# Gathering with the selection held in TensorE, and turning rows in two row groups, in a fused graph-attention and routed-FFN kernel

## The chip, the cores and the metric

The kernel runs on one core of one Trainium2 chip. The metric is the device time of one execution in microseconds (us), on that core. Before the change the median of three runs is 1848.0 us (1847.97 to 1849.69). TensorE (PE in the rows) does the matrix products, VectorE (DVE) and ScalarE (ACT) work on vectors and read PSUM, GpSimd (POOL) works on SBUF alone, SyncE (SP) starts the transfers.

## The reference, cut to what matters

128 graphs of 64 nodes with 384 features each. Two residual blocks: graph attention with 12 heads under an adjacency mask, and a block that routes, for every graph, 10 of 64 tokens through attention and the others through a pooled mixing, with a feed-forward net (384 to 1536 to 384) on top.

```python
y = layernorm(x)                                    # first norm
p = softmax(where(adj > 0, q(y) @ k(y).T / sqrt(32) + beta * adj, -9e15))
x1 = x + p @ v(y)                                   # per graph, 12 heads
nh = layernorm(layernorm(x1))                       # second norm
score = sigmoid(nh @ Wr + br)                       # one number per token
chosen = the 10 tokens of the graph with the lowest score
pooled = sum(score / sum(score) * nh)               # per graph
att = softmax(q2(nh[chosen]) @ k2(nh).T / sqrt(32)) @ v2(nh) @ Wo + bo
mix = (nh + score * pooled) @ Wm + bm
h = layernorm(x1) + where(chosen, att, mix)
n2 = layernorm(h)                                   # third norm
out = h + gelu(n2 @ W1 + bf1) @ W2 + bf2
```

## The kernel before, in words

The 8192 tokens go in 16 groups of 512, and a group is four tiles of 128 tokens; a tile holds two graphs, one in partitions 0 to 63 and one in 64 to 127. Group 0 and group 15 are written out, groups 1 to 14 are one loop body. All engines run their own list of instructions, in the order in which the code is written, and wait on semaphores; no scheduler changes that order. Weights stay in SBUF, split into a high and a low f16 half, so that each product is three f16 matmuls (`product`, its matmul is L1263).

TensorE's list weaves two groups together: beside the attention of group g stands the feed-forward net of group g-1. Its first layer is cut into 12 pieces (`feed1`, 9 matmuls of 512 columns), its second layer into 24 (`feed2`, 6 matmuls of 384 columns, L1329). The tables FILL1 and FILL say how many of these pieces stand at each place of the list; the places are those where TensorE would otherwise wait for VectorE or ScalarE.

Four kinds of steps in that list matter here, all with f32 operands:

- The first norm's rows `y` and the third norm's rows `n2` are turned so that features lie in the partitions (`turn`, L1271): three transposes of 128x128 for each of four tiles, so 12 a group for each norm. ScalarE copies a turned tile out of PSUM as the high half (`transposed`, L655), VectorE takes the low half (`low`, L921).
- The attention probabilities of a tile are turned by six transposes of 128x128, two heads each (`turn_probs`, L1438). `weigh` (L1453) multiplies them with the values, graph by graph, each graph into its own 64 columns of the array. ScalarE's L703 and VectorE's L994 make the two halves in between.
- The gather (L1521). VectorE builds Z, a selection matrix with 20 columns that pick the chosen tokens of a tile's two graphs and 2 columns for the pooled mean. For each of three feature chunks and four tiles the tokens `nh` (128x128) are loaded into the array and the 22 columns of Z are streamed through: the result comes out with features in the partitions, as the query product needs it.
- `turn_nh` turns the second norm's rows as `turn` does; the change leaves it alone.

A transpose is a matmul whose stationary side is the data and whose moving side is the identity. In the profile's names, `psum<-const,space_p` reads: moving `const`, stationary `space_p`.

A part of the list after the gather is used below: `gat_hi` and `gat_lo` (ScalarE L764, VectorE L1107), the query product (80 columns), scores of the chosen tokens (L1544), a softmax on VectorE and ScalarE that ends in L1170, eight transposes of it (L1588), its halves (L788, L1184) and the product with the values (L1597). Two feed2 pieces stand ahead of L1597 and three ahead of L1588 (FILL[10]).

Of the kernel before, what the change touches and what calls it, by code (L numbers as in the profile page):

```python
# [11 lines left out]
P = 128  # L12
# [35 lines left out]
def gnn_ffn_kernel(nc, x, adj, w, consts, out, groups=GROUPS):  # L48
    ctx = ExitStack()
    with ctx:  # L50
# [101 lines left out]
        unchosen = sb("unchosen", [P, TILES])  # L152
        Z = sb("Z", [P, TILES, ZT])
        Y = sb("Y", [P, TILES * YW + YM], F16)
# [80 lines left out]
        def ctx_head(buf, i):  # L235
# [7 lines left out]

        T1_BANK, V_BANK, K_BANK, Q_BANK = [1, 2, 4, 5], [0, 3, 4, 5], [1, 5, 0], [3, 2, 4]
        S_BANK = 2
        PT_BANK, PV_BANK, T2_BANK, V2_BANK, K2_BANK = [0, 2, 0, 2], [4, 5, 4, 5], [4, 0, 1, 5], [3, 2, 4, 5], [0, 1, 3]
        BC_BANK, GP_BANK, YT_BANK, Q2_BANK, PW_BANK, S2_BANK = 2, 4, 5, 1, 0, 2
        PT2_BANK, CX_BANK, O_BANK, MIX_BANK, SC_BANK, T3_BANK = 4, 0, 3, [3, 4, 5, 0], [0, 3, 1, 2], [0, 3, 2, 4]
        gp_all = psum[:, GP_BANK, 0:KC * TILES * ZT].rearrange("p (c t k) -> p c t k", t=TILES, k=ZT)
        gp_gathered, gp_pooled = gp_all[:, :, :, 0:2 * TOPK], gp_all[:, :, :, 2 * TOPK:ZT]  # L250
# [6 lines left out]
        POOL_SETUP = 6  # L257
        ROWS_IN = 16 * 5
# [8 lines left out]
            x1_ready stats2 norm2 hid_ready nh_ready t2_ps nT_hi nT_lo v2_ps v2_hi v2_lo  # L267
            k2_ps k2_hi k2_lo diag_set bc_ps z_set gp_ps y_set yt_ps YT_set
            gat_hi gat_lo pool_hi pool_lo q2_ps q2_set qB_hi qB_lo pw_ps R_lo_set R_hi s2_ps
# [214 lines left out]
        def _(pl):  # L484
# [6 lines left out]
            pl.memset(Y[:, :], 0.0).then_inc(s["setup_pool"], 1)  # L491
            pl.memset(minus_half[:, :], -0.5).then_inc(s["setup_pool"], 1)
            pl.wait_ge(s["setup_pool"], POOL_SETUP - 1)

# [121 lines left out]
        def _(act):  # L616
# [35 lines left out]
            def transposed(dst, t, o, ready, g, signal):  # L652

                act.wait_ge(ready, count(g, TILES, t + 1))
                act.copy(dst[0][:, :, t, :], bank(o, width=D).rearrange("p (c n) -> p c n", c=KC)).then_inc(signal, 1)  # L655

            def v_high(g, t):
                act.wait_ge(s["v_ps"], count(g, TILES, t + 1))
                act.copy(v_stage[:, 0, t, :].rearrange("p (a w) -> p a w", w=VW)[:, :, 0:HD],
                         bank(V_BANK[t], width=D).rearrange("p (a d) -> p a d", d=HD)).then_inc(s["v_hi"], 1)  # L660

            def first_steps():
                make_y(0)
                high(KC)
                for t in range(TILES):
                    transposed(space_t_tiles, t, T1_BANK[t], s["t1_ps"], 0, s["yT_hi"])
                high(KC)
                for t in range(TILES):
                    v_high(0, t)
                    if t < KC:  # L670
                        high(1)

            def both(g, feed, more):
# [126 lines left out]
                if more:  # L800
                    for t in range(TILES):
                        transposed(space_t_tiles, t, T1_BANK[t], s["t1_ps"], g + 1, s["yT_hi"])
                for t in range(TILES):
# [5 lines left out]
                for t in range(TILES):  # L809
                    transposed(n2T, t, T3_BANK[t], s["t3_ps"], g, s["n2T_hi"])  # L810
                if first:
# [12 lines left out]
        def _(dve):  # L824
# [93 lines left out]
            def low(dst, t, o, ready, g, signal):  # L918
# [3 lines left out]
                                  dst[0][:, :, t, :], ALU.subtract).then_inc(signal, 1)  # L922

            def y_stats(g, t):
                dve.wait_ge(s["x_in"], count(g, 16, 16))
                stats(t, xin[:, t, :], norm1, s["stats1"])
# [13 lines left out]
            def first_steps():  # L940
                for t in range(TILES):
                    y_stats(0, t)
                lows(KC)
                for t in range(TILES):
                    low(space_t_tiles, t, T1_BANK[t], s["yT_hi"], 0, s["yT_lo"])
                lows(KC)
                prepare_vectors()
                finish_mask(0)
                for t in range(TILES):
                    v_low(0, t)  # L950
                    if t < KC:
                        lows(1)

            def both(g, feed, more):
# [111 lines left out]
                if first:  # L1066
                    dve.wait_ge(s["same_set"], 4)
                for t in range(TILES):
                    last = dve.tensor_scalar(diag[:, t, :], ident2[:, :], score[:, t:t + 1], None, ALU.mult)
# [154 lines left out]
                def y_low(t):  # L1224
                    if more:
                        low(space_t_tiles, t, T1_BANK[t], s["yT_hi"], g + 1, s["yT_lo"])

# [15 lines left out]
                for t in range(TILES):  # L1243
                    low(n2T, t, T3_BANK[t], s["n2T_hi"], g, s["n2T_lo"])
                if first:
# [9 lines left out]
        def _(pe):  # L1255
# [61 lines left out]
            def feed2(f, t, part):  # L1317
# [14 lines left out]
                if part == PARTS - 1:  # L1332
                    last.then_inc(s["f2_ps"], 1)

            def front_turns(g):

                for t in range(TILES):
                    if t >= 2 and not (isinstance(g, int) and g == 0):
                        pe.wait_ge(s["mix_read"], count(g - 1, TILES, t))
                    turn(y, t, T1_BANK[t], s["y_ready"], g, s["t1_ps"])  # L1340
# [41 lines left out]
            def body(g, feed, more):  # L1382
# [48 lines left out]

                def turn_probs(t):
                    pe.wait_ge(s["p_exp"], count(g, TILES, t + 1))
                    if t == 1:
                        pe.wait_ge(s["s_read"], count(g, TILES, TILES))
                    for a in range(PAIRS):
                        o = psum[:, PT_BANK[t] + a // 3, (a % 3) * P:(a % 3) * P + P]
                        last = pe.transpose(o, space_p[:, (t * PAIRS + a) * P:(t * PAIRS + a + 1) * P], ident)  # L1438
                    last.then_inc(s["pt_ps"], 1)

                def weigh(t):
# [5 lines left out]
                    for a in range(PAIRS):  # L1447
                        for n, (i, j) in enumerate(((0, 0), (0, 1), (1, 0))):
                            for b in range(2):
                                o = psum[b * NODES:(b + 1) * NODES, PV_BANK[t], a * 2 * VW:(a + 1) * 2 * VW]  # L1450
                                col = slice(a * P + b * NODES, a * P + (b + 1) * NODES)
                                rhs = vB[:, t % 2, j, b, :].rearrange("p (e k) -> p e k", e=2)[:, :, a * VW:(a + 1) * VW]
                                last = pe.matmul(o, pT[t % 2][i][:, col], rhs, start=(n == 0), stop=(n == 2))  # L1453
# [22 lines left out]
                also(FFN_O, FFN_K)  # L1476
                fill1(FILL1[TILES])
                fill(FILL[0])
                turn_probs(0)
# [37 lines left out]
                pe.wait_ge(s["z_set"], count(g, 1, 1))  # L1517
                for c in range(KC):
                    for t in range(TILES):
# [103 lines left out]
                fill(FILL[17])  # L1623
                for t in range(TILES):
                    if more and t != 2:
                        pe.wait_ge(s["v_lo"], count(g + 1, TILES, min(t + 1, 3)))
                    if t == 2:
                        pe.wait_ge(s["h_ready"], count(g, TILES, TILES))
                    turn(n2, t, T3_BANK[t], s["n2_ready"], g, s["t3_ps"])
                needs(FFN_2 - 1)  # L1630
# [57 lines left out]
```

## Time and profile before

| what | value |
|---|---|
| median of the runs | 1848.0 us |
| the profiled execution, its own time | 1844.54 us |
| its span, from first to last instruction | 1842.6 us |
| TensorE busy | 1785.5 us (97%) |
| VectorE, ScalarE, GpSimd busy | 60%, 50%, 39% |
| mean granted TensorE clock | 0.983 |

Busy time of TensorE counts pipelined matmuls with modelled ends: a row of 0.33 us can start 0.16 us after the one before. So what a step costs is read from where the next one starts, not from its own length.

### The profile page before, as it was taken

The page shows a single profiled execution, that of the slowest core. Times are in us where ns is not written, and L with a number is a line of the kernel's source. Part 1 is how long each engine was busy: PE and PEld are TensorE (multiplying, and loading weights), DVE is VectorE, ACT ScalarE, POOL GpSimd, SP SyncE. Part 2 cuts the span into 40 slices and gives each one's busy share as a digit, 9 for nine tenths or more (in the row PEclk, how much of TensorE's full clock was granted, in tenths as well). Part 3 has the DMA queues.
Part 4 walks back from the last instruction along what each step waited for, and adds up shares of the span by engine and source line. Part 5 has one row for each costly group of instructions (what it writes and reads, how often), then busy time and mean ns, then how long its engine had stood idle before and what let it go on. Part 6 is the DMA issues. An engine that isn't in the chain of part 4 may idle for free.

```text
span 1842.6 us, 46129 instructions
## 1 busy us (share of the span) xinstructions
PE 1785.5 (97%) x18257; PEld 1079.8 (59%) x18257; DVE 1110.0 (60%) x3191; ACT 919.6 (50%) x1665; POOL 727.1 (39%) x991
## 2 busy tenths in 40 slices
PE   6789999999999999999999999999999999999989
PEld 3565655656566565655656565565655656565554
DVE  6765664747656574765747556574765747466450
ACT  4546455454554546355454555545455454545533
POOL 2234344434343433443444433443444344434422
PEclk9779999999999999999999999999999999999999
DMA  5210101001010100101001010100101001010000
GB/s 177 69 39 11 39 20 35 20 14 34 16 39 20 34 10 16 39 20 34 24 11 34 16 39 20 34 15 13 36 20 36 23 11 34 16 39 19 15 14 18
DMA packets 70796, 54.03 MB, mean 29 GB/s; under 512 B 47418, under 2 KB 70548, under 8 KB 70548
## 3 DMA queue, kind: packets, MB, share of 16 engines
q1 hardware_dynamic: 70548, 50.60, 9.7%
q8 instruction: 171, 2.80, 0.6%
q14 instruction: 77, 0.63, 0.1%
HBM read 25.01 MB, written 12.58 MB: 20 GB/s over the span
## 4 chain that ended last, share of the span: by engine, by line
PE 86%; DVE 9%; POOL 2%; issue 2%; ACT 0%; DMA 0%; DVEq 0%; POOLq 0%; SPq 0%; ACTq 0%
PE psum L1263 47%; PE psum L1329 16%; PE psum L1555 5%; PE psum L1521 3%; PE psum L1271 2%; PE psum L1428 2%; PE psum L1453 2%; PE psum L1438 2%; PE psum L1544 2%; POOL x L562 2%; PE psum L1597 1%; DVE x L1005 1%; DVE space_u L994 1%; PE psum L1300 1%; DVE scratch L1080 1%
## 5 line engine op out<-in xcount | busy, mean ns | idle before, releaser
L508 POOL TENSOR_TENSOR hT_lo<-space_g,hT_hi 128x512 f16<-128x512 f32 x192 | 222.2, 1157 | 361.1 <-ACT hT_hi L643 361.1
L1263 PE MATMUL psum<-space_n,w_hi 128*128 128x512 f16 x1152 | 344.6, 381 | 1.6 <-DVE space_n L921 1.6
L500 POOL TENSOR_TENSOR rstd<-ve,minus_half 128x1 f32<-128x1 f32 (+1 forms) x192 | 116.8, 608 | 382.4 <-DVE neg_mean L909 380.5
L1329 PE MATMUL psum<-w_hi,hT_lo 128*128 128x384 f16 x768 | 250.8, 327 | 0.0
L1329 PE MATMUL psum<-w_hi,hT_hi 128*128 128x384 f16 x768 | 250.6, 326 | 0.0
L1329 PE MATMUL psum<-w_lo,hT_hi 128*128 128x384 f16 x768 | 250.5, 326 | 0.0
L1263 PE MATMUL psum<-space_n,w_lo 128*128 128x512 f16 x576 | 218.8, 380 | 0.0
L642 ACT ACTIVATE space_g<-psum,vecs 128x512 f32<-128x512 f32 x192 | 132.1, 688 | 170.6 <-PE psum L1263 170.2
L1263 PEld LDWEIGHTS psum<-space_n,w_hi 128*128 128x128 f16 x1152 | 107.4, 98 | 127.8 <-issue 3.7
L994 DVE TENSOR_TENSOR space_u<-psum,space_u 128x768 f16<-128x768 f32 x64 | 60.8, 951 | 157.9 <-ACT space_u L703 157.9
L985 DVE TENSOR_TENSOR space_p<-psum,mask 128x768 f32<-128x768 f32 x64 | 61.3, 958 | 126.0 <-PE psum L1428 126.0
L1263 PE MATMUL psum<-w_v_hi,space_t_hi 128*128 128x384 f16 (+1 forms) x384 | 127.4, 332 | 4.8 <-DVE space_t_lo L921 4.4
L643 ACT ACTIVATE hT_hi<-psum,vecs 128x512 f16<-128x512 f32 x192 | 130.6, 680 | 0.0
L1263 PE MATMUL psum<-w_v_hi,space_t_lo 128*128 128x384 f16 (+1 forms) x384 | 126.6, 330 | 0.0
L1263 PE MATMUL psum<-w_v_lo,space_t_hi 128*128 128x384 f16 (+1 forms) x384 | 126.5, 329 | 0.0
L562 POOL TENSOR_TENSOR x<-x,xin 128x384 f32<-128x384 f32 x64 | 63.9, 998 | 147.8 <-DVE x L1005 147.8
L1263 PE MATMUL psum<-space_t_hi,w_qk_hi 128*128 128x512 f16 x288 | 109.2, 379 | 0.1
L1263 PE MATMUL psum<-space_t_lo,w_qk_hi 128*128 128x512 f16 x288 | 109.2, 379 | 0.0
L1263 PE MATMUL psum<-space_t_hi,w_qk_lo 128*128 128x512 f16 x288 | 109.2, 379 | 0.0
L1329 PEld LDWEIGHTS psum<-w_hi,hT_lo 128*128 128x128 f16 x768 | 75.1, 98 | 49.8
L1329 PEld LDWEIGHTS psum<-w_hi,hT_hi 128*128 128x128 f16 x768 | 76.3, 99 | 44.8
L1329 PEld LDWEIGHTS psum<-w_lo,hT_hi 128*128 128x128 f16 x768 | 75.1, 98 | 45.3
(247 smaller groups left out, 4094.1 us busy)
## 6 DMA issues: line engine op xcount, KB each, us to landing
vB<-space_v SPq DMA_DIRECT2D x256, 49.5 KB, 2.0
xin<-x_dram SPq DMA_DIRECT2D x16, 768.0 KB, 4.8
out_dram<-resid SPq DMA_DIRECT2D x64, 192.0 KB, 1.9
hT_hi<-L_ffn_W_dram SPq DMA_DIRECT2D x4, 576.0 KB, 4.0
adj_in<-adj_dram SPq DMA_DIRECT2D x16, 128.0 KB, 4.6
hT_lo<-L_ffn_W_dram SPq DMA_DIRECT2D x3, 576.0 KB, 3.9
hT_hi<-L_gnn_Wv_dram SPq DMA_DIRECT2D x1, 576.0 KB, 5.9
hT_hi<-L_gnn_Wk_dram SPq DMA_DIRECT2D x1, 576.0 KB, 7.0
```

Source lines behind the costliest of these rows:

```text
L500: steps.done(pl.tensor_tensor(rstd[:, t, :], ve[:, t, :], minus_half[:, 0:n], ALU.pow))
L508: pl.tensor_tensor(hT[1][:, m, :], gel[m % 2][:, :], hT[0][:, m, :], ALU.subtract)\
L562: pl.tensor_tensor(x1[:, t, :], att[:, t, :], xin[:, t, :], ALU.add).then_inc(s["x1_ready"], 1)
L642: act.activation(gel[m % 2], bank(6 + m % 2), ACT.Gelu, bias=bf1[:, m:m + 1])
L643: act.activation(hT[0][:, m, :], bank(6 + m % 2), ACT.Gelu, bias=bf1[:, m:m + 1])\
L985: dve.tensor_tensor(by_bank, sc, allowed, ALU.add).then_inc(s["s_read"], 1)
L994: dve.tensor_tensor(pT[t % 2][1].rearrange("p (b n) -> p b n", b=2), banks(PT_BANK[t], 2)[:, :, 0:D], pT[t % 2][0].rearrange("p (b n) -> p ...
L1263: last = pe.matmul(o, lhs(k, a), rhs(k, b), start=(n == 0), stop=(n == total_ - 1))
L1271: last = pe.transpose(bank(o)[:, c * P:(c + 1) * P], src[:, t, c * P:(c + 1) * P], ident)
L1329: last = pe.matmul(bank(6 + t % 2, width=D), hT[a][:, m, t * P:(t + 1) * P], w_2[b][:, m, :], start=(n == 0), stop=(n == 3 * HC - 1))
L1521: last = pe.matmul(bank(GP_BANK)[:, o:o + ZT], nh[:, t, c * P:(c + 1) * P], Z[:, t, :], start=True, stop=True)
L1555: last = pe.matmul(bank(MIX_BANK[t], width=D), nT[a][:, c, tok], w_m[b][:, c, :], start=(n == 0), stop=(n == 3 * KC - 1))
```

## The change

It touches three kinds of steps.

1. Turning `y`, `n2` and the probabilities. Instead of one transpose with all 128 rows and an identity of 128 columns there are two, one for each graph: rows 0 to 63 and rows 64 to 127, each with 64 rows and 64 columns of identity, into two different PSUM banks. For `y` and `n2` two tiles are turned together (`turn_pair`): 12 such transposes, then one signal for both tiles. Inside the loop a small f16 matmul of 2 columns stands ahead of each pair. ScalarE and VectorE copy as many elements as before, by bank and not by tile (`turned_pair`, `low_pair`), and what waited for one tile now waits for its pair.
2. The gather. Z is padded to 32 columns and becomes the stationary side; `nh` (384 columns) is streamed. Four matmuls, one for each tile, write to partitions 0, 32, 64 and 96. Since features now lie along the row, ScalarE copies the result to SBUF (`rows`) and three transposes of 128x128 turn it.
3. The tables and waits. One feed2 piece goes from ahead of L1588 to between the gather and its new transposes (FILL[10] from 3 to 2, FILL[18] = 1). The wait for the last read of the scores is moved ahead of the first feed2 pieces.

```diff
-        FILL = [4, 2, 1, 3, 2, 1, 0, 1, 1, 2, 3, 2, 1, 0, 0, 0, 1, 0]
+        FILL = [4, 2, 1, 3, 2, 1, 0, 1, 1, 2, 2, 2, 1, 0, 0, 0, 1, 0, 1]
...
+            def turned_half(u, o):
+                return bank(o[u // 2][u % 2], width=D).rearrange("p (n c q) -> p c n q", n=2, c=KC)
+            def half_pair(dst, u):
+                b = u % 2
+                return dst[:, :, u // 2 * 2:u // 2 * 2 + 2, b * NODES:(b + 1) * NODES]
...
+            def turned_pair(dst, u, o, ready, g, signal):
+                act.wait_ge(ready, count(g, TILES, 2 * (u // 2) + 2))
+                act.copy(half_pair(dst[0], u), turned_half(u, o)).then_inc(signal, 1)
...
+                act.copy(rows[:, :], bank(GP_BANK, width=D)).then_inc(s["rows_set"], 1)
+                act.wait_ge(s["gt_ps"], count(g, 1, 1))
...
+            def turn_pair(src, t, o, ready, g, signal):
+                pe.wait_ge(ready, count(g, TILES, t + 2))
+                if not isinstance(g, int):
+                    pe.matmul(psum[:, o[0], 0:2], ident_h[:, :], ident_h[:, 0:2], start=True, stop=True)
+                for n in range(2):
+                    for c in range(KC):
+                        for b in range(2):
+                            own = slice(b * NODES, (b + 1) * NODES)
+                            col = (n * KC + c) * NODES
+                            last = pe.transpose(psum[:, o[b], col:col + NODES], src[own, t + n, c * P:(c + 1) * P],
+                                                ident[own, own])
+                last.then_inc(signal, 2)
...
-                    pe.wait_ge(s["yT_lo"], count(g, TILES, t + 1))
+                    pe.wait_ge(s["yT_lo"], count(g, TILES, 2 if t < 2 else TILES))
...
                     for a in range(PAIRS):
-                        o = psum[:, PT_BANK[t] + a // 3, (a % 3) * P:(a % 3) * P + P]
-                        last = pe.transpose(o, space_p[:, (t * PAIRS + a) * P:(t * PAIRS + a + 1) * P], ident)
+                        for b in range(2):
+                            own = slice(b * NODES, (b + 1) * NODES)
+                            o = psum[:, PT_BANK[t] + b, a * NODES:(a + 1) * NODES]
+                            last = pe.transpose(o, space_p[own, (t * PAIRS + a) * P:(t * PAIRS + a + 1) * P],
+                                                ident[own, own])
...
-                for c in range(KC):
-                    for t in range(TILES):
-                        o = (c * TILES + t) * ZT
-                        last = pe.matmul(bank(GP_BANK)[:, o:o + ZT], nh[:, t, c * P:(c + 1) * P], Z[:, t, :],
-                                         start=True, stop=True)
+                for t in range(TILES):
+                    last = pe.matmul(psum[32 * t:32 * t + 32, GP_BANK, 0:D], Z[:, t, :], nh[:, t, :],
+                                     start=True, stop=True)
                 last.then_inc(s["gp_ps"], 1)
                 also(FFN_1 + 1)
+                fill(FILL[18])
+                pe.wait_ge(s["rows_set"], count(g, 1, 1))
+                for c in range(KC):
+                    last = pe.transpose(bank(GT_BANK)[:, c * P:(c + 1) * P], rows[:, c * P:(c + 1) * P], ident)
+                last.then_inc(s["gt_ps"], 1)
```

On TensorE, in the loop body, the gather stands like this before, between feed2 pieces (`hT`) and the query product (`gat_hi`):

```order
L1521 MATMUL psum<-Z,space_n 128x22 x12
L1329 MATMUL psum<-w_hi,hT_hi 128x384
L1329 MATMUL psum<-w_lo,hT_hi 128x384
L1329 MATMUL psum<-w_hi,hT_lo 128x384
L1329 MATMUL psum<-w_hi,hT_hi 128x384
L1329 MATMUL psum<-w_lo,hT_hi 128x384
L1329 MATMUL psum<-w_hi,hT_lo 128x384
L1263 MATMUL psum<-gat_hi,w_q_hi 128x80
```

And with the change, in the same place (its lines have other numbers, feed2 is L1354):

```order
L1561 MATMUL psum<-space_n,Z 32x384 x4
L1354 MATMUL psum<-w_hi,hT_hi 128x384
L1354 MATMUL psum<-w_lo,hT_hi 128x384
L1354 MATMUL psum<-w_hi,hT_lo 128x384
L1354 MATMUL psum<-w_hi,hT_hi 128x384
L1354 MATMUL psum<-w_lo,hT_hi 128x384
L1354 MATMUL psum<-w_hi,hT_lo 128x384
L1568 MATMUL psum<-const,rows 128x128 x3
L1354 MATMUL psum<-w_hi,hT_hi 128x384
```

Twelve narrow matmuls became four wide ones, and a feed2 piece and three transposes stand between them and the feed2 piece that was there before.

On TensorE, in the loop body, the first norm's turns stand like this before, ahead of the step that adds the scattered rows (L1570):

```order
L1271 MATMUL psum<-const,space_n 128x128 x3
L1269 REGISTER_ALU
L1271 MATMUL psum<-const,space_n 128x128 x3
L1269 REGISTER_ALU
L1271 MATMUL psum<-const,space_n 128x128 x3
L1269 REGISTER_ALU
L1271 MATMUL psum<-const,space_n 128x128 x3
L1570 MATMUL psum<-RA,YT 128x384
```

And with the change, in the same place (L1615 is the step that was L1570):

```order
L1364 MATMUL psum<-ident_h 128x2
L1370 MATMUL psum<-const,space_n 128x64 x12
L1362 REGISTER_ALU
L1364 MATMUL psum<-ident_h 128x2
L1370 MATMUL psum<-const,space_n 128x64 x12
L1615 MATMUL psum<-RA,YT 128x384
```

Four turns of three became two blocks of twelve half-height ones, each behind a 2-column matmul that uses the whole array.

## Rows read from the trace of the kernel before

**Rows 1.** The page, part 1: span, busy time, share and instructions.

```profile
span 1842.6 us, 46129 instructions
PE 1785.5 (97%) x18257; PEld 1079.8 (59%) x18257; DVE 1110.0 (60%) x3191; ACT 919.6 (50%) x1665; POOL 727.1 (39%) x991
```

**Rows 2.** Waits of TensorE: waiter, releaser, us in total, times, longest.

```profile
PE psum L1453 <- DVE space_u L994: 8.8, 19, 1.9
```

**Rows 3.** Timeline of TensorE, probabilities turned: start, length, line, tile form, times.

```profile
182.91 0.33 PE L1329 MATMUL psum<-w_hi,hT_lo 128*128 128x384 f16 x1
183.07 1.47 PE L1438 MATMUL psum<-const,space_p 128*128 128x128 f32 x12
184.38 0.33 PE L1329 MATMUL psum<-w_hi,hT_hi 128*128 128x384 f16 x1
```

**Rows 4.** Timeline of TensorE, eight transposes of 120x120 and what follows.

```profile
230.29 0.99 PE L1588 MATMUL psum<-const,space_g 120*128 120x120 f32 x8
231.11 0.33 PE L1329 MATMUL psum<-w_hi,hT_hi 128*128 128x384 f16 x1
```

**Rows 5.** Timeline of TensorE around the first weighing, in column halves.

```profile
186.17 0.33 PE L1329 MATMUL psum<-w_hi,hT_lo 128*128 128x384 f16 x1
186.42 0.76 PE L1453 MATMUL psum<-vB,space_u 128*64 128x66 f16 x36
187.12 0.88 PE L1438 MATMUL psum<-const,space_p 128*128 128x128 f32 x6
187.83 0.33 PE L1329 MATMUL psum<-w_hi,hT_hi 128*128 128x384 f16 x1
```

**Rows 6.** Timeline of ScalarE, the first two exponentials.

```profile
181.95 1.58 ACT L699 ACTIVATE space_p<-space_p 128x768 f32<-128x768 f32 x2
```

**Rows 7.** Timeline of VectorE, then TensorE, ahead of the second weighing.

```profile
188.09 0.95 DVE L994 TENSOR_TENSOR space_u<-psum,space_u 128x768 f16<-128x768 f32 x1
...
188.64 0.33 PE L1329 MATMUL psum<-w_hi,hT_lo 128*128 128x384 f16 x1
189.09 0.29 PE L1453 MATMUL psum<-vB,space_u 128*64 128x66 f16 x6
```

**Rows 8.** Timeline of TensorE and VectorE, the first norm's turns and what follows.

```profile
241.31 1.47 PE L1271 MATMUL psum<-const,space_n 128*128 128x128 f32 x12
242.62 0.33 PE L1570 MATMUL psum<-RA,YT 112*128 112x384 f16 x1
...
242.40 1.02 DVE L921 TENSOR_TENSOR space_t_lo<-psum,space_t_hi 128x384 f16<-128x384 f32 x2 [0.27 <-ACT space_t_hi L655]
...
243.61 0.33 PE L1570 MATMUL psum<-RA,YT 112*128 112x384 f16 x1
```

**Rows 9.** Timeline of TensorE, one f32 product of 256 columns, then the gather.

```profile
210.02 0.59 PE L1511 MATMUL psum<-space_g,ones 128*128 128x256 f32 x2
210.45 0.38 PE L1263 MATMUL psum<-space_t_hi,w_k_hi 128*128 128x512 f16 x1
...
213.84 2.86 PE L1521 MATMUL psum<-Z,space_n 128*128 128x22 f32 x24 [0.31 <-DVE Z L1095]
216.54 0.32 PE L1329 MATMUL psum<-w_hi,hT_hi 128*128 128x384 f16 x1
...
217.67 0.25 PE L1263 MATMUL psum<-gat_hi,w_q_hi 128*128 128x80 f16 x1
```

**Rows 10.** Timeline of ScalarE, a copy of 384 columns out of PSUM.

```profile
206.49 0.47 ACT L718 CAST space_v<-psum 128x384 f16<-128x384 f32 x1
```

**Rows 11.** Timeline of VectorE and TensorE, end of the second softmax.

```profile
229.07 0.76 DVE L1170 TENSOR_TENSOR space_g<-space_n,rden 120x256 f32<-120x256 f32 x2
231.90 1.22 DVE L1184 TENSOR_TENSOR space_n<-psum,space_n 128x480 f16<-128x480 f32 x2 [0.19 <-ACT space_n L788]
...
233.18 0.50 PE L1597 MATMUL psum<-space_n,space_v 128*128 128x80 f16 x9
```

**Rows 12.** A stretch: busy us of each engine, PEclk (granted clock), DMA share, GB/s.

```profile
217.40:220.80 3.40, 3.40 (x34) 2.69 (x33) 1.06 (x6) 0.57 (x2) 2.58 (x4) 0.50 0.13 46
```

More of the change, by code:

```diff
@@ L152, in gnn_ffn_kernel @@
         unchosen = sb("unchosen", [P, TILES])
-        Z = sb("Z", [P, TILES, ZT])
+        Z = sb("Z", [P, TILES, 32])
+        rows = sb("rows", [P, D])
         Y = sb("Y", [P, TILES * YW + YM], F16)
@@ L492, in _ @@
             pl.memset(minus_half[:, :], -0.5).then_inc(s["setup_pool"], 1)
+            pl.memset(Z[:, :, :], 0.0).then_inc(s["setup_pool"], 1)
             pl.wait_ge(s["setup_pool"], POOL_SETUP - 1)
@@ L665, in first_steps @@
                 for t in range(TILES):
[L666 removed]
+                    turned_pair(space_t_tiles, t, T1_BANKS, s["t1_ps"], 0, s["yT_hi"])
                 high(KC)
@@ L809, in both @@
                 for t in range(TILES):
-                    transposed(n2T, t, T3_BANK[t], s["t3_ps"], g, s["n2T_hi"])
+                    turned_pair(n2T, t, T3_BANKS, s["t3_ps"], g, s["n2T_hi"])
                 if first:
@@ L922, in low, with low_pair @@
                                   dst[0][:, :, t, :], ALU.subtract).then_inc(signal, 1)
+            def low_pair(dst, u, o, ready, g, signal):
+                dve.wait_ge(ready, count(g, TILES, u + 1))
+                dve.tensor_tensor(half_pair(dst[1], u), turned_half(u, o), half_pair(dst[0], u), ALU.subtract)\
+                   .then_inc(signal, 1)
             def y_stats(g, t):
@@ L944, in first_steps @@
                 for t in range(TILES):
-                    low(space_t_tiles, t, T1_BANK[t], s["yT_hi"], 0, s["yT_lo"])
+                    low_pair(space_t_tiles, t, T1_BANKS, s["yT_hi"], 0, s["yT_lo"])
                 lows(KC)
@@ L1067, in both @@
                     dve.wait_ge(s["same_set"], 4)
+                    dve.wait_ge(s["setup_pool"], POOL_SETUP - 1)
                 for t in range(TILES):
@@ L1225, in y_low @@
                     if more:
-                        low(space_t_tiles, t, T1_BANK[t], s["yT_hi"], g + 1, s["yT_lo"])
+                        low_pair(space_t_tiles, t, T1_BANKS, s["yT_hi"], g + 1, s["yT_lo"])
                 y_low(0)
@@ L1243, in both @@
                 for t in range(TILES):
-                    low(n2T, t, T3_BANK[t], s["n2T_hi"], g, s["n2T_lo"])
+                    low_pair(n2T, t, T3_BANKS, s["n2T_hi"], g, s["n2T_lo"])
                 if first:
@@ L1333, in feed2 @@
                     last.then_inc(s["f2_ps"], 1)
+            def turn_pair(src, t, o, ready, g, signal):
[10 more added lines that the diff above has]
+                last.then_inc(signal, 2)
             def front_turns(g):
-                for t in range(TILES):
-                    if t >= 2 and not (isinstance(g, int) and g == 0):
-                        pe.wait_ge(s["mix_read"], count(g - 1, TILES, t))
-                    turn(y, t, T1_BANK[t], s["y_ready"], g, s["t1_ps"])
+                for t in range(0, TILES, 2):
+                    if t == 2 and not (isinstance(g, int) and g == 0):
+                        pe.wait_ge(s["mix_read"], count(g - 1, TILES, 3))
+                    turn_pair(y, t, T1_BANKS[t // 2], s["y_ready"], g, s["t1_ps"])
             def front_values(g):
@@ L1432, in turn_probs @@
                 def turn_probs(t):
+                    pe.wait_ge(s["const_in"], 16)
                     pe.wait_ge(s["p_exp"], count(g, TILES, t + 1))
-                    if t == 1:
-                        pe.wait_ge(s["s_read"], count(g, TILES, TILES))
                     for a in range(PAIRS):
-                        o = psum[:, PT_BANK[t] + a // 3, (a % 3) * P:(a % 3) * P + P]
-                        last = pe.transpose(o, space_p[:, (t * PAIRS + a) * P:(t * PAIRS + a + 1) * P], ident)
+                        for b in range(2):
[3 more added lines that the diff above has]
+                                                ident[own, own])
                     last.then_inc(s["pt_ps"], 1)
@@ L1477, in body @@
                 fill1(FILL1[TILES])
+                pe.wait_ge(s["s_read"], count(g, TILES, TILES))
                 fill(FILL[0])
@@ L1623, in body @@
                 fill(FILL[17])
[L1624 to L1629, printed above, removed]
+                for t in range(0, TILES, 2):
+                    if more:
+                        pe.wait_ge(s["v_lo"], count(g + 1, TILES, 2 if t == 0 else 3))
+                    turn_pair(n2, t, T3_BANKS[t // 2], s["n2_ready"], g, s["t3_ps"])
                 needs(FFN_2 - 1)
```

16 lines of the change are left out of this document (8 added, 8 removed).

## The prediction

> **What bounds the kernel now.** I read the page first: TensorE is busy 97% of a span of 1842.6 us, VectorE 60% [rows 1]. Then the waits of TensorE: apart from the start, the largest is 8.8 us on the probabilities' low half, in 19 cases of 64 [rows 2]. So the list of TensorE sets the time, and an edit is worth what it takes out of that list, except where the next instruction waits for another engine anyway. Then I went through one group of the loop in the timeline and read each step's price from where the next step starts.
>
> A feed2 matmul of 384 columns takes 0.16 us (182.91 to 183.07), and twelve full transposes 1.31 us (183.07 to 184.38), 0.109 each [rows 3]. Eight transposes with 120 moving columns take 0.82 us, 0.1025 each [rows 4]. The price goes with the moving columns, 0.85 ns each; the load of 128 stationary columns is hidden. An f32 product of 256 columns leaves two records in 0.43 us, 0.215 each, so 0.84 ns a column and record, two records for one matmul [rows 9]. The gather's 24 records stand 0.112 us apart for 22 columns (19 ns of streaming) [rows 9]: there the f32 loads set the pace.
>
> **What a row-half block costs.** No transpose with 64 rows is in the trace. Two things bound it.
>
> Streaming: 64 columns at 0.85 ns are 0.055 us; with a start cost as above, 0.056. If the halves run side by side, a pair takes 0.056; if not, 0.112. The nearest row is the weighing, where two graphs use two column halves: 36 matmuls of 66 columns from 186.42 to 187.12, less 0.10 for the way out, 0.033 a pair, where one after the other would need 2 x 0.028 [rows 5]. Side by side, then, with loads hidden. I take 0.056.
>
> The way in and out: from feed2 to the weighing 0.25 us instead of 0.16, so 0.09 for going from the whole array to halves. The last weighing matmul starts at about 186.98 (0.76 less a 0.20 record after 186.42), the next by rhythm at 187.01; the full transpose starts at 187.12: 0.10 on the way back. And six transposes after it take 0.71 (187.12 to 187.83) where 6 x 0.109 = 0.655: 0.055 for a first load that nothing hides [rows 5]. A block of six pairs behind whole-array work therefore costs 0.09 + 0.055 + 0.335 + 0.10 = 0.58 us.
>
> A page speaks against the gain: the Trainium skill, "TensorE: Matmul & The Clock Gate", Part 3 (The mechanism), says that a weight load overlaps with running matmuls only when their row groups differ. The full transposes all use the same rows and still come every 0.109 us with loads of 0.055 hidden [rows 3, 5], so the trace speaks against the rule; by the rule a half's load and its matmul would follow each other, 0.11 a pair, which is the first rival.
>
> **The change part by part, for one group of the loop.**
>
> - Probabilities, tiles 0 and 1 together: 1.31 before. After: 0.09 + 0.055 + 0.335 for tile 0, to 183.55. Tile 1 needs the second exponential, which ends at 183.53 [rows 6], and a signal's 0.05; so 183.6, + 0.335 + 0.10 = 184.04 instead of 184.38. Gain 0.34.
> - Tile 2: it stands between the first and the second weighing, with one feed2 piece, and the second weighing waits already. Feed2 is streamed by 188.80, 0.09 for the switch, but L994 ends at 189.04 and the weighing starts at 189.09 [rows 7]. L994 hangs on the first weighing. Gain 0.
> - Tile 3: three feed2 pieces cover that chain. The switch out of the weighing was paid before; 0.71 becomes 0.055 + 0.335 + 0.10 = 0.49. Gain 0.22.
> - First norm's rows: 1.31 (241.31 to 242.62) [rows 8]. After: two blocks of 0.58 and the 2-column matmuls, 0.01 each: 1.18. But ScalarE's first copy now waits for a whole pair, about 0.17 later (0.48 of turning instead of 0.33). VectorE's first two low halves then end at 243.59 instead of 243.42, and the fourth L1570, at 243.61 before, needs the second of them [rows 8]. Gain 0; the rest of VectorE's chain to the third norm shifts by 0.17 and stays ahead of TensorE. Third norm's rows: the same 1.31 and 1.18, nothing waits closely. Gain 0.13.
> - Gather: from 213.84 to the query product at 217.67, 3.83 [rows 9]. After: four matmuls of two records of 0.32 (384 columns). The second record of a tile must follow its first in the same 32 columns, and the next tile's first can start beside it: five steps, 1.60. Alone one after another it is eight, 2.56; all four tiles beside each other two, 0.64. No row shows four column groups or f32 in column groups; the weighing's rhythm, in order and side by side [rows 5], is nearest to five. Then 0.05 + 1.60 + 0.10, a feed2 piece 0.98 (it covers the end of the last record, 0.16, and ScalarE's copy, 0.47 [rows 10]), three transposes 0.33, and as before 1.13 for the second feed2 piece and the copies (216.54 to 217.67): 4.19. Cost 0.36.
> - One feed2 piece less ahead of L1588: TensorE comes 0.98 earlier, at 229.31, but L1170 ends at 229.83 [rows 11], so L1588 runs from 229.9, not 230.29 [rows 4]. Behind it L1184 could start 0.2 earlier (it waited 0.19 for the copies) and end at 232.92; L1597 starts at about 232.98, not 233.18. Of 0.98 only 0.2 is left as a gain: where a cover is gone, the softmax's chain on VectorE is late next.
> - The earlier wait for the scores costs nothing: they are read long before. More work on ScalarE, 0.47 a group, falls in a stretch where it waits for TensorE. VectorE copies the same number of elements.
>
> Sum: 0.34 + 0 + 0.22 + 0 + 0.13 - 0.36 + 0.20 = 0.53 us a group. Groups 1 to 15 make 8.0. Group 0 has no feed-forward pieces to fill with and runs partly at the lower clock; I leave it at 0, within 2 either way.
>
> **The clock.** Behind the gather of group 1 the granted clock is 0.50, 1.2 GHz, from 217.4 to 220.8 [rows 12]; the same holds in two more of 15 groups. Before it TensorE had run the gather's narrow matmuls. Each such stretch loses up to 1.7 us (3.4 x 0.5), I take 1.5. The new gather streams 384 columns without pause, so I count the three as gone, 4.5; the bounds are 0 and, if other groups get such a stretch at the short turns, a loss of as much.
>
> Together 12.5 off the profiled execution's span of 1842.6. That execution took 1844.54 in all; the runs' median is 3.5 above it. I take the same difference from the median: 1848.0 - 12.5 = 1835.5, say 1836.
>
> **The rivals.**
>
> 1. The halves do not run side by side: a pair takes 0.112. First and third norm: 2 x (0.09 + 0.055 + 0.67 + 0.10) = 1.83 instead of 1.31, -0.52 each; tiles 0 and 1: 1.59 instead of 1.31, -0.28; tile 3: -0.11; gather and softmax -0.16. Sum -1.6 a group, 24 in 15; with the clock's 4.5: 1867. It decides from 0.076 a pair on (0.53 and the clock's 0.3 a group, over the 42 pairs that no other wait hides). For it: no row shows f32 in halves. Against it: the weighing, and the hidden loads.
> 2. The gather's four tiles run beside each other, 0.64: 0.96 more a group, 14 in all, 1822. The Trainium skill, "TensorEngine Tiling (Array Packing)", Theoretical Speedup, gives up to four times for a small side of at most 32. Against it: two records a matmul in the same columns, and in the weighing a column half's next matmul starts only a round later.
> 3. The gather's tiles run one after another, 2.56: 14 less, 1850, as before.
> 4. Switching costs more with f32 halves than with the weighing's f16: for 12 switches that count in a group (four at each norm, two and one at the probabilities, two at the gather less one that is idle time) 0.1 more each is 1.2 a group, 18: 1854. It decides from 0.07 each. For it: the 2-column matmuls split each norm's turns in two blocks, and a full record lasts 0.27 where the next starts after 0.109, so a full drain could be 0.16. Against it: 0.09 and 0.10 were read at switches of both kinds.
>
> **How the numbers follow.** Forecast 0.46, its own range 1830 to 1845; rivals 0.18, 0.15, 0.11, 0.10. A difference under 0.2% (3.7 us) cannot be told from none. Faster: 0.41 of the forecast, rival 2 whole, 0.01 of rival 3: 0.57. Same: 0.05 of the forecast, 0.06 of rival 3, 0.02 of rival 4: 0.13. Slower: rival 1, 0.04 of rival 3, 0.08 of rival 4: 0.30. The range goes from 1820, just past rival 2, to 1868, just past rival 1.
>
> **What would show it.** In the loop: twelve half transposes of one block spanning 0.34 us plus the first load, pairs starting within some ns; tiles 0 and 1 done in about 0.97; feed2 0.1 after a block's last rhythm. The gather's eight records in five steps of 0.32. L1588's counterpart newly waiting for L1170, some 0.6 us a group. No granted clock of 0.50 between groups 1 and 14. The forecast is wrong if a pair takes over 0.08, if the gather takes two or eight steps, or if waits of TensorE grow by more than 1 us a group at a place not named here.

## The result, and the profile after

The kernel with the change takes 1821.1 us (median of 4 runs, 1820.2 to 1821.4) against 1848.4 for the kernel before on the same chip: 0.9853 of it, interval 0.9839 to 0.9867. The forecast was 1836. The direction was right and the time lies inside the range, but the gain is 27 us where 12 were forecast. It is the time that the second rival gave, 1822. Executions of one kernel differ by some us, and the longer ones have the lower mean granted clock: nine of the kernel before, on another chip, go from 1843.4 us at 0.984 to 1849.4 at 0.981.

The first rows are the page's head and the largest waits of TensorE (waiter, releaser, us, times, longest).

```profile
span 1819.0 us, 47408 instructions
PE 1747.2 (96%) x18873; PEld 1010.1 (56%) x18873; DVE 1108.8 (61%) x3191; ACT 926.3 (51%) x1681; POOL 726.3 (40%) x992
```

```profile
PE psum L1494 <- DVE space_u L1018: 13.8, 34, 1.9
...
PE psum L1633 <- DVE space_g L1195: 10.9, 16, 3.5
...
PE psum L1561 <- DVE Z L1120: 4.6, 15, 0.3
```

TensorE is busy 38 us less than before, the span is 23.6 shorter [rows 1]. Most of the difference went into waits: the weighing (L1494, L1453 before) waits 5 us more than before [rows 2], and the softmax's turns (L1633, L1588 before) now wait for VectorE in every group, as the prediction said.

The gather in TensorE's timeline (start, length, line, form, times, idle time before):

```profile
319.71 0.85 PE L1561 MATMUL psum<-space_n,Z 128*32 128x384 f32 x8 [0.31 <-DVE Z L1120]
320.50 0.34 PE L1354 MATMUL psum<-w_hi,hT_hi 128*128 128x384 f16 x1
...
322.95 0.21 PE L1288 MATMUL psum<-gat_hi,w_q_hi 128*128 128x80 f16 x1
```

And its line in the same stretch (length min/median/max in ns, first and last start):

```profile
L1561 PE MATMUL psum<-space_n,Z x8: 486/498/510, 319.7 to 320.1; 128*32 128x384 f32 x8
```

The last of eight records starts 0.4 us after the first, and the next matmul 0.79 after the first. From the gather to the query product it is 3.24 now (319.71 to 322.95), 3.83 before [rows 9].

The softmax, then the two norms' turns:

```profile
332.95 0.33 PE L1354 MATMUL psum<-w_hi,hT_lo 128*128 128x384 f16 x1
333.78 1.01 PE L1633 MATMUL psum<-const,space_g 120*128 120x120 f32 x8 [0.50 <-DVE space_g L1195]
...
344.82 0.17 PE L1364 MATMUL psum<-ident_h 128*128 128x2 f16 x1
344.92 0.59 PE L1370 MATMUL psum<-const,space_n 64*128 64x64 f32 x12
345.44 0.18 PE L1364 MATMUL psum<-ident_h 128*128 128x2 f16 x1
...
346.07 0.34 PE L1615 MATMUL psum<-RA,YT 112*128 112x384 f16 x1
...
346.91 0.33 PE L1616 MATMUL psum<-A_lo,YT 80*128 80x384 f16 x1
347.19 0.34 PE L1615 MATMUL psum<-RA,YT 112*128 112x384 f16 x1
...
356.30 0.17 PE L1364 MATMUL psum<-ident_h 128*128 128x2 f16 x1
...
357.55 0.39 PE L1288 MATMUL psum<-space_t_hi,w_qk_hi 128*128 128x512 f16 x1
```

TensorE could start L1633 0.16 after the last feed2 matmul and stands idle 0.67 more (332.95 to 333.78). Each norm's turns take 1.25 (344.82 to 346.07, 356.30 to 357.55), 1.31 before [rows 8]. But the fourth L1615 comes 0.28 after the matmul ahead of it, where others follow after 0.16: a new wait of 0.12.

The probabilities:

```profile
397.83 0.33 PE L1354 MATMUL psum<-w_hi,hT_lo 128*128 128x384 f16 x1
398.09 1.09 PE L1478 MATMUL psum<-const,space_p 64*128 64x64 f32 x24
399.11 0.34 PE L1354 MATMUL psum<-w_hi,hT_hi 128*128 128x384 f16 x1
...
396.87 1.58 ACT L715 ACTIVATE space_p<-space_p 128x768 f32<-128x768 f32 x2
...
401.86 0.59 PE L1478 MATMUL psum<-const,space_p 64*128 64x64 f32 x12
402.38 0.34 PE L1354 MATMUL psum<-w_hi,hT_hi 128*128 128x384 f16 x1
...
403.83 0.77 PE L1494 MATMUL psum<-vB,space_u 128*64 128x66 f16 x36 [0.30 <-DVE space_u L1018]
```

The way in costs 0.10 (397.83 to 398.09 is 0.26 where 0.16 is the rhythm), tiles 0 and 1 take 1.02 (1.31 before [rows 3]), tile 2 takes 0.52 (0.71 before [rows 5]), and what tile 2 gives is lost in the wait ahead of the second weighing. Inside the first block tile 1's first half turn starts at 398.59, 0.14 after ScalarE ends the second exponential (396.87 + 1.58), and tile 1 takes 0.52 from there.

The stretches right behind the gather in groups 1 and 6 (busy us of each engine, granted clock, DMA share, GB/s), where the clock was 0.50 before [rows 12]; group 11 reads alike:

```profile
214.20:217.60 3.40, 3.40 (x43) 2.56 (x42) 1.87 (x8) 1.40 (x4) 3.15 (x5) 1.00 0.18 65
756.70:760.10 3.40, 3.40 (x43) 2.50 (x41) 1.87 (x8) 1.36 (x5) 3.25 (x5) 1.00 0.18 65
```

All are at full clock, 2.4 GHz. Group 0 has become shorter as well. Its gather and query product after the change:

```profile
91.67 0.85 PE L1561 MATMUL psum<-space_n,Z 128*32 128x384 f32 x8
...
95.98 0.25 PE L1288 MATMUL psum<-gat_hi,w_q_hi 128*128 128x80 f16 x1 [0.97 <-DVE gat_lo L1132]
```

That is 4.31; before it was 8.51, with the granted clock at 0.56 during the old gather, in the last row here:

```profile
90.62 4.84 PE L1521 MATMUL psum<-Z,space_n 128*128 128x22 f32 x24
...
99.13 0.23 PE L1263 MATMUL psum<-gat_hi,w_q_hi 128*128 128x80 f16 x1
...
90.60:95.20 4.60, 4.60 (x26) 4.60 (x25) 2.06 (x5) 0.00 (x0) 4.60 (x5) 0.56 0.00 0
```

How much of this the gather brought is not shown: in the two runs below that keep the old gather the same stretch takes 5.7, with the low clock at another place, and from 20 to 134 us the mean granted clock is 0.81 both before and after.

### The profile page after: what moved, and what is told of

It is laid out like the page before. It is cut to its first block, busy times and chain, and to the rows that moved or that the text cites. A ratio compares the mean times of both kernels' runs of the same rounds, so it can differ in the third digit from the quotient of the medians.

```text
span 1819.0 us, 47408 instructions
## 1 busy us (share of the span) xinstructions
PE 1747.2 (96%) x18873; PEld 1010.1 (56%) x18873; DVE 1108.8 (61%) x3191; ACT 926.3 (51%) x1681; POOL 726.3 (40%) x992
## 4 chain that ended last, share of the span: by engine, by line
PE 83%; DVE 11%; issue 3%; POOL 2%; ACT 0%; DMA 0%; DVEq 0%; POOLq 0%; SPq 0%; ACTq 0%
PE psum L1288 48%; PE psum L1354 15%; PE psum L1600 4%; PE psum L1467 2%; PE psum L1494 2%; PE psum L1589 2%; POOL x L573 2%; PE psum L1370 2%; PE psum L1642 1%; PE psum L1478 1%; DVE x L1029 1%; DVE space_u L1018 1%; DVE bn L918 1%; PE psum L1633 1%; PE psum L1615 1%
## 5 line engine op out<-in xcount | busy, mean ns | idle before, releaser
L1354 PE MATMUL psum<-w_hi,hT_hi 128*128 128x384 f16 x768 | 251.2, 327 | 0.0
L1354 PE MATMUL psum<-w_hi,hT_lo 128*128 128x384 f16 x768 | 250.3, 326 | 0.0
L1354 PE MATMUL psum<-w_lo,hT_hi 128*128 128x384 f16 x768 | 250.3, 326 | 0.0
L1354 PEld LDWEIGHTS psum<-w_hi,hT_hi 128*128 128x128 f16 x768 | 74.9, 98 | 56.2 <-issue 9.4
L1354 PEld LDWEIGHTS psum<-w_hi,hT_lo 128*128 128x128 f16 x768 | 75.1, 98 | 49.8
L1354 PEld LDWEIGHTS psum<-w_lo,hT_hi 128*128 128x128 f16 x768 | 75.2, 98 | 44.0
```

The source lines that it names most:

```text
L1354: last = pe.matmul(bank(6 + t % 2, width=D), hT[a][:, m, t * P:(t + 1) * P], w_2[b][:, m, :], start=(n == 0), stop=(n == 3 * HC - 1))
```

## Experiments

Groups 1 to 13 are compared by medians of the times between the same starts in the two traces; a gain is positive.

**The gather alone.** The kernel before with parts 2 and 3 of the change, the probabilities and norms left as they were.

```diff
+                for t in range(TILES):
+                    last = pe.matmul(psum[32 * t:32 * t + 32, GP_BANK, 0:D], Z[:, t, :], nh[:, t, :],
+                                     start=True, stop=True)
```

> The kernel before with the new gather alone: Z as stationary side, the copy of the rows, three transposes, one feed2 piece moved. Theory (the gather's four tiles run beside each other, two steps of 0.33 us): the stretch from the gather to the query product falls from 3.83 to 3.24 us, the stretch up to L1588 falls by 0.3, so 0.88 us in each of 15 groups, 13; the granted clock no longer falls behind the gather, 5 more; in the first group about 3. Together about 21 us of the 27: ratio 0.9886. Rival (the half turns carry most of the gain, the gather costs 0.16 a group as forecast): 2 us slower, or with the clock's share 2 us faster: ratio 0.999 to 1.001.

Measured 1826.9 us (1824.3 to 1830.5), 0.9904 [0.9890, 0.9918]; the 0.9886 that was expected lies just outside, while the steps came as expected: gather to query product 3.83 to 3.24, softmax +0.31, all else as before; group 0 +3.1. The stretch behind its first gather in the loop, one of three that were at 0.50:

```profile
213.70:217.10 3.40, 3.40 (x43) 2.52 (x42) 1.87 (x8) 1.35 (x5) 3.19 (x5) 1.00 0.16 60
```

So the gather, with the piece that moved, carries two thirds of the gain (0.0096 of 0.0147; by the traces 0.87 of 1.2 us a group), and the clock goes with it. The rival, a gather worth nothing, falls.

**The probabilities alone.** The kernel before with the half turns of L1478.

```diff
+                        for b in range(2):
+                            own = slice(b * NODES, (b + 1) * NODES)
+                            o = psum[:, PT_BANK[t] + b, a * NODES:(a + 1) * NODES]
```

> The kernel before with the probabilities alone turned graph by graph. Theory (a block of half turns costs 0.09 in, 0.055 for the first load, 0.056 a pair, 0.10 out): tiles 0 and 1 gain 0.2, tile 2 nothing, tile 3 0.17, so 0.36 us in 15 groups, 5.4: ratio 0.997, and the granted clock still falls behind the gather in three groups. Rival (the half turns carry most of the gain): 12 us and more, ratio below 0.9935.

Measured 1839.1 (1834.2 to 1846.0), 0.9966 [0.9951, 0.9981], as expected. In its trace the way in is -0.09, tiles 0 and 1 +0.285, tile 3 +0.18, tile 2 nothing: 0.37 a group. The low clock is still there behind the old gather, as in group 13:

```profile
1528.50:1531.90 3.40, 3.40 (x23) 2.39 (x24) 0.68 (x4) 0.66 (x4) 3.32 (x5) 0.50 0.16 60
```

**The norms alone.** The kernel before with `turn_pair` for both norms.

```diff
-                for t in range(TILES):
+                for t in range(0, TILES, 2):
...
-                    turn(y, t, T1_BANK[t], s["y_ready"], g, s["t1_ps"])
+                    turn_pair(y, t, T1_BANKS[t // 2], s["y_ready"], g, s["t1_ps"])
```

> The kernel before with the first and third norm's rows alone turned in pairs of tiles. Theory (each norm's two blocks cost 1.25 us where the full turns cost 1.31, and the later copies add a wait of 0.12 to 0.14 us behind each): 0.06 - 0.14 + 0.06 - 0.12 = -0.14 us a group, 2 us slower, and about 1 us more in the first group, where the copies wait for a pair: ratio 1.001 to 1.002. Rival (as forecast, 0.13 us a group gained at the third norm): ratio 0.999. Rival (the half turns carry most of the gain): ratio below 0.995.

Measured 1848.0 (1846.6 to 1853.0), 1.0013 [1.0004, 1.0021]. First norm +0.065, then -0.145 at the step that adds the scattered rows; third norm +0.06; and the low clock comes four times in the loop, as here:

```profile
438.00:441.40 3.40, 3.40 (x34) 2.72 (x33) 1.08 (x5) 0.40 (x4) 2.89 (x4) 0.51 0.16 60
```

Alone, then, this part gains nothing. The expected time came out for another reason than expected: the wait of 0.12 behind the third norm does not show, a group loses 0.02 and not 0.14, and a fourth stretch at the low clock, some 1.5 us, stands in its place.

**The change without the norms.** The changed kernel with both norms turned tile by tile again.

```diff
-                    turn_pair(y, t, T1_BANKS[t // 2], s["y_ready"], g, s["t1_ps"])
+                    turn(y, t, T1_BANK[t], s["y_ready"], g, s["t1_ps"])
```

> The changed kernel with the norms' rows turned tile by tile as before; gather and probabilities stay changed. Theory (the paired norms cost 0.14 us a group and 1 us in the first): 2 to 3 us faster than the changed kernel, about 1818, ratio 0.9840. Rival (the paired norms gain what their rhythm says, 0.06 a norm): 2 us slower than the changed kernel, ratio 0.9863.

Measured 1821.0 (1818.3 to 1824.5), 0.9861 [0.9846, 0.9875]: the changed kernel's 0.9853 lies inside this interval. A group takes 108.4 us in both. The theory's 0.9840 lies outside, the rival's 0.9863 within; the paired norms are worth nothing that can be measured. The gather's 0.87 and the probabilities' 0.36 of the runs above make up the group's 1.2. The profiled execution, the longest at a mean clock of 0.981, had 41 us at clock 0.50 in its first group and was some 3.6 us longer there; the shortest, 1818.3, had 0.987.

**Strips and halves by themselves.** The changed kernel with a probe at its end (twice the same, in one execution): f16 matmuls over the whole array, between them four f32 matmuls of 384 columns into strips 0,1,2,3, then 0,0,1,1, then 0,0,0,0; twelve half turns in alternating halves, in one half, and six and six. The probe's values go nowhere.

```diff
+            def select(strips):
+                for n, j in enumerate(strips):
+                    pe.matmul(psum[32 * j:32 * j + 32, n, 0:D], Z[:, n, :], hid[:, n, :], start=True, stop=True)
...
+                select([0, 1, 2, 3])
...
+                select([0, 0, 1, 1])
...
+                select([0, 0, 0, 0])
```

> The changed kernel with a probe behind its last product, twice the same: four selections of 384 f32 columns into the column strips 0,1,2,3, then into 0,0,1,1, then into 0,0,0,0, then twelve half transposes with halves in turn, twelve in one half, and six in one half followed by six in the other, each behind six full f16 matmuls of 0.16 us. Theory (first records of neighbouring matmuls in different strips run beside each other, then their second records; the same strip goes one after another): 0,1,2,3 takes two steps, 0.66 us; 0,0,0,0 eight, 2.56; 0,0,1,1 between them, 1.6 if the list is kept in order with passes grouped only over neighbours that differ, 1.28 if each strip runs for itself. Halves in turn 0.056 a pair, 0.34 for twelve; in one half 0.055 each, 0.66; six and six 0.61, since only the border of the two halves overlaps. Rival (five steps by order, the two steps in the kernel come from somewhere else): 0,1,2,3 takes 1.6 here.

TensorE's timeline of the first round, in that order (the second has the same lengths within 0.01):

```profile
1817.31 0.85 PE L1697 MATMUL psum<-space_k,Z 128*32 128x384 f32 x8
1818.09 1.15 PE L1693 MATMUL psum<-w_hi,hT_hi 128*128 128x384 f16 x6
1819.17 1.49 PE L1697 MATMUL psum<-space_k,Z 128*32 128x384 f32 x8
1820.59 1.15 PE L1693 MATMUL psum<-w_hi,hT_hi 128*128 128x384 f16 x6
1821.67 2.77 PE L1697 MATMUL psum<-space_k,Z 128*32 128x384 f32 x8
1824.37 1.15 PE L1693 MATMUL psum<-w_hi,hT_hi 128*128 128x384 f16 x6
1825.45 0.59 PE L1702 MATMUL psum<-const,space_k 64*128 64x64 f32 x12
1825.98 1.15 PE L1693 MATMUL psum<-w_hi,hT_hi 128*128 128x384 f16 x6
1827.06 0.96 PE L1702 MATMUL psum<-const,space_k 64*128 64x64 f32 x12
1827.95 1.15 PE L1693 MATMUL psum<-w_hi,hT_hi 128*128 128x384 f16 x6
1829.03 0.77 PE L1702 MATMUL psum<-const,space_k 64*128 64x64 f32 x12
1829.72 1.15 PE L1693 MATMUL psum<-w_hi,hT_hi 128*128 128x384 f16 x6
```

Eight records take 0.78 in four strips, 1.42 in two, 2.70 in one. The starts lie at 1817.31 (four within 20 ns) and 1817.65 (four); in two strips in pairs 13 ns apart at 1819.17, .52, .84 and 1820.16; in one strip every 0.32. So a strip takes its records one after another, 0.32 each, and the strips run for themselves: two, four, eight steps. By an order of the list, as the forecast had it, four strips would take five steps and two strips seven; neither is seen. Twelve half turns take 0.53 in alternating halves, 0.89 in one half, 0.69 as six and six. In alternating halves the pairs start 0.0625 apart, as single turns do in one half; the same 0.0625 stands in the loop.

**The piece put back.** The changed kernel with the moved feed2 piece where it stood before.

```diff
-        FILL = [4, 2, 1, 3, 2, 1, 0, 1, 1, 2, 2, 2, 1, 0, 0, 0, 1, 0, 1]
+        FILL = [4, 2, 1, 3, 2, 1, 0, 1, 1, 2, 3, 2, 1, 0, 0, 0, 1, 0, 0]
```

> The changed kernel with the moved feed2 piece back ahead of L1633 (FILL[10] = 3, FILL[18] = 0). Theory (the piece is covered at neither place: behind the gather TensorE then waits for ScalarE's copy, 0.16 for the last record, 0.05, 0.47 and 0.05, less the 0.1 way out, so 0.64 instead of 0.98 of work; ahead of L1633 the softmax's chain hid 0.7 of the 0.98): the gather's stretch falls from 3.24 to 2.9, the stretch up to L1633 rises by 0.31; 0.03 us a group, no difference, 1821, ratio 0.985. Rival (moving the piece is what brought the gain): 0.9 us a group slower, 13 us, ratio 0.9925.

Measured 1821.8 (1819.8 to 1823.2), 0.9869 [0.9852, 0.9885]: no difference to the changed kernel. Its timeline, at the gather and at the softmax:

```profile
320.59 0.85 PE L1561 MATMUL psum<-space_n,Z 128*32 128x384 f32 x8 [0.31 <-DVE Z L1120]
322.05 0.55 PE L1568 MATMUL psum<-const,rows 128*128 128x128 f32 x3 [0.60 <-ACT rows L779]
...
334.71 0.99 PE L1633 MATMUL psum<-const,space_g 120*128 120x120 f32 x8
```

The wait goes from L1633 to L1568: +0.26 before the query product, -0.31 at the softmax. A piece covers one of the two, and it matters little which.

**Finer pieces.** The changed kernel without the paired norms, feed2 cut into 48 pieces of 3 matmuls, and one old piece taken from between the second and third weighing: half of it ahead of the gather, half ahead of the softmax's turns.

```diff
-        PARTS = 6
+        PARTS = 12
...
-        FILL = [4, 2, 1, 3, 2, 1, 0, 1, 1, 2, 2, 2, 1, 0, 0, 0, 1, 0, 1]
+        FILL = [8, 4, 2, 4, 4, 2, 0, 3, 2, 4, 5, 4, 2, 0, 0, 0, 2, 0, 2]
```

> The changed kernel with the norms' rows turned tile by tile, feed2 in 48 pieces of 3 matmuls, and two of them taken from ahead of the third weighing (which has 1.2 us to spare), one put ahead of the gather, one ahead of the second softmax's transposes. Theory (TensorE's list sets the time and these two waits, 0.47 and 0.66, can hide 0.49 each): the third weighing comes 0.98 earlier, VectorE's chain gives 0.4 of it back at the fourth, so 0.57 us a group, 8 us faster than the changed kernel: 1812, ratio 0.981. Rival (VectorE's chain is late everywhere behind): no difference from the changed kernel, 1821, ratio 0.985.

Measured 1812.1 (1810.8 to 1812.5), 0.9815 [0.9801, 0.9828]: faster than both kernels. The waits of its TensorE:

```profile
PE psum L1461 <- DVE space_u L999: 17.9, 33, 1.9
...
PE psum L1600 <- DVE space_g L1176: 3.2, 1, 3.2
```

The wait for the softmax, 16 times in the changed kernel, is left once; the one for Z is gone from the list; the weighing waits 0.3 more ahead of its last tile. Per group +0.98 where the piece stood, -0.31 at the last weighing, -0.11 at the gather, nothing at the softmax: 0.56, and the groups are 107.83 us apart instead of 108.4.

**One block for each norm.** The changed kernel with all 24 half turns of a norm behind one 2-column matmul.

```diff
-                if not isinstance(g, int):
+                if not isinstance(g, int) and t == 0:
...
+                pe.wait_ge(s["y_ready"], count(g, TILES, TILES))
```

> The changed kernel with each norm's 24 half transposes in one block: both pairs' waits stand ahead of it and there is one 2-column matmul instead of two. Theory (a border between whole-array and half work costs 0.09 + 0.055 + 0.10): each norm's turns fall from 1.25 to 1.00 us; at the first norm VectorE's low halves then end no earlier and the wait at the fourth scattered tile grows by the same 0.25; at the third norm 0.2 remains after a wait for the last rows: 0.2 us a group, 3 us, 1818, ratio 0.984. Rival (the border costs nothing, the 1.25 comes from the pairs' rhythm): no change in the length of the turns.

Measured 1821.3 (1820.2 to 1821.6), 0.9867 [0.9852, 0.9883]; the 0.984 that was expected lies outside. The timeline at the first norm:

```profile
345.04 0.17 PE L1363 MATMUL psum<-ident_h 128*128 128x2 f16 x1
345.13 0.96 PE L1369 MATMUL psum<-const,space_n 64*128 64x64 f32 x24
346.03 0.34 PE L1615 MATMUL psum<-RA,YT 112*128 112x384 f16 x1
...
346.54 0.33 PE L1616 MATMUL psum<-A_lo,YT 80*128 80x384 f16 x1
346.95 0.34 PE L1615 MATMUL psum<-RA,YT 112*128 112x384 f16 x1
347.12 0.33 PE L1616 MATMUL psum<-A_lo,YT 80*128 80x384 f16 x1
347.41 0.34 PE L1615 MATMUL psum<-RA,YT 112*128 112x384 f16 x1
```

The block takes 0.99 instead of 1.25, as it should by the price of the borders. But the third and fourth L1615 now wait (0.41 and 0.29 after the matmul ahead): -0.25, the whole gain. At the third norm +0.26 stand against -0.12 ahead of it, and the last group is 1.2 longer. So at the first norm the copies and low halves, which start only after a pair or a block, set the time, and not the turning. A group of the loop is 0.12 shorter than the changed kernel's.

## Why the prediction was right or wrong

Per group of the loop, in us, from the traces of before and after:

| step | forecast | measured |
|---|---|---|
| gather to query product | -0.36 | +0.60 |
| softmax, one piece less | +0.20 | +0.31 - 0.02 |
| probabilities, tiles 0 and 1 | +0.34 | +0.285 - 0.10 |
| tile 2 / tile 3 | 0 / +0.22 | 0 / +0.18 |
| first norm | 0 | +0.06 - 0.14 |
| third norm | +0.13 | +0.06 |
| sum | 0.53 | 1.2 |

The groups are 109.61 us apart before and 108.4 after, which is the sum. In some groups up to 0.27 stands at the loop's jump back, where the trace names no releaser, before and after alike in kind; its mean is some 0.1 larger after, so 1.1 a group. Fifteen groups make 16.4; the clock 4.6 (groups 1, 6 and 11 took 111.09, 111.20 and 111.17 us, the others 109.6); group 0 gains 2.6 by its end. Together 23.6, the difference of the spans. The medians differ by 27 since the profiled execution of before was 3.8 below its median (1844.54 against 1848.38) and that of after (1821.0) was not; why the other runs of before were longer no trace shows.

**The step that failed**: "The second record of a tile must follow its first in the same 32 columns, and the next tile's first can start beside it: five steps, 1.60." The first half holds: in one strip records stand 0.32 apart. The rest was wrong: nothing holds back the other strips, all four start within 20 ns, and it is two steps, 0.64. With 0.64 in the same sum the gather comes to 3.23, and 3.24 was measured; the difference of 0.96 a group is 14 us, as rival 2 had it. The span's gain was 11 above the forecast: 14 more here and 2.6 in group 0, less some 6 for the terms below and the loop's jump. I had taken the rhythm of the weighing, [rows 5], for a rule of order in the list; the probe's 0,0,1,1 in four steps shows that there is none. The records do not say which matmul they belong to, but two of one strip are never 13 ns apart in the pass 0,0,0,0, so each pair in the pass 0,0,1,1 is one of each strip. The sign of being wrong that the prediction named for the gather, two steps, is the one that came. That rival 2's 1822 lies within 1 us of the median is in part luck: in spans it means 1815.7 (26.9 off 1842.6), and 1819.0 was measured; the 3.5 that the forecast added from the profiled execution to the median were not there after the change.

The Trainium skill, "TensorEngine Tiling (Array Packing)", Theoretical Speedup, gives up to four times for a small side of at most 32; the trace agrees for f32 too (2.70 us to 0.78, 3.5 times, the way out included).

**The price of halves** was nearly right: 0.05 for the first load, 0.10 in and 0.09 to 0.10 out, but 0.0625 a pair where 0.056 was taken from the price per column of wider turns. Rivals 1 (0.112 a pair) and 4 (dearer switches) fall. The Trainium skill, "TensorE: Matmul & The Clock Gate", Part 3 (The mechanism), says in its list of what overlaps that a load overlaps running matmuls only where the row groups differ, though above that it also allows a load into a background weight buffer. Here twelve turns in one and the same half take 0.89 with the way out, 0.0625 each, where load and streaming in turn would take 0.11. The trace does not agree with the first of the two.

**Terms mis-sized.** At tiles 0 and 1 the gain is 0.19 and not 0.34, by tile 1: it starts 0.14 after the second exponential, where 0.05 was taken for the signal, which makes 0.07, and from there it takes 0.52, where 0.435 was worked out: its first load is not hidden either (0.05), and six pairs are 0.04 longer. The third norm came to 0.06 and not 0.13: a block with its 2-column matmul takes 0.62 (344.82 to 345.44), where 0.59 was worked out, again by the price of a pair. At the first norm the wait of the fourth L1615 that I named as the end of the gain became a loss of 0.08. At the softmax the turns come 0.31 earlier, where 0.39 was worked out, but 0.29 of it reach the product with the values and not 0.20: the delay that I saw in L1184 behind them did not come.

**The clock** was right: three stretches, 4.5 forecast, 4.6 measured, and the run with the gather alone shows that it hangs on the gather: none of the seven traces with the new gather has such a stretch in the loop, and the three with the old one have three, four and four. Which property of the old gather brings them (its narrow moving side, its loads, its number of matmuls) no run separates. **Group 0** was left at 0 within 2 and gains 2.6; that this is the gather's is not shown, since among all traces with the new gather the second gather starts between 210.7 and 214.8 us, and with the old one between 211.5 and 213.9.

## What to carry to other kernels

Where a narrow operand is on the moving side, try it as the stationary one: four small selections in four 32-column strips run at once, f32 too, and a long stream replaces loads that set the pace. Before pricing turns or switches, look at which engine ends the next wait: of 1.0 us freed ahead of the softmax 0.3 were left, and at the norms nothing, while moving one piece of filler, in halves, to two such waits gave some 8 us (0.56 a group). When a rule of order is inferred from one rhythm in a trace, and of another kind of matmul, give its absence more than a small chance.

## What the hardware showed unexpectedly

An f32 matmul of 384 columns leaves two records 0.32 us apart, and its strip works on them for itself: 0.78 us for four strips, 1.42 for two, 2.70 for one, switches included. Half-height f32 turns in a single half come every 0.0625 us, full ones every 0.109, and pairs in both halves every 0.0625 as well: the second half is free. In six and six a record of 0.27 us, the length that elsewhere only the first of a half has, stands at 1829.21, after three turns of the first half; so read, the second half starts there (0.69 in all, not 0.89), and the list's order binds halves loosely as well.
